# TensorE's weight tiles moved to another start address: a two-layer residual kernel with its fp32r tiles in two groups

## The chip, the cores and the metric

The kernel runs on one core of one Trainium2 chip. The metric is the device time of one execution in microseconds (us); a lower time is better. The kernel before took 208.57 us, the median of three runs (208.47 to 208.72).

## The reference

Eight sequences of 256 tokens with 256 features pass through two residual layers, all in float32.

```
x = x + L0(x)      # wi (1024x256), relu, wo (256x1024); each with a common and an expert low-rank term
                   #   hidden = relu(x wi' + 2 (x A') B');  out = hidden wo' + 2 (hidden A2') B2'
                   #   the expert's factors (rank 16, beside rank 16 in common) are chosen per sequence
x = x + L1(x)      # fc1 (1024x256) + bias, gelu (exact), then
                   #   192 outputs from the shared fc2 and 64 from the sequence's expert, each + bias
```

## The kernel before

**Numbers in two parts.** The matrices and the activations are float32. Each is split into a high part, rounded to the type fp32r by ScalarE (a copy into a tile named `..._hi`), and a low part, which VectorE makes by subtracting the high part from the float32 value (`..._lo`). TensorE then forms three products, high x high, high x low and low x high (`products`, L340 to L342). A matrix of 128 rows and 128 columns is the stationary operand of each product, and the activations move through it: 512 columns (a pair of sequences) or 256 columns (one sequence). I call a matmul with 512 moving columns wide, one with 256 narrow. Every matmul has a weight load of its own ahead of it, also where the matrix is the same as in the matmul before.

**Stages.** Sequences are handled in four pairs. Per pair: `a_base` (L374, L378, L382) multiplies by `wi`; `unit_low` (L409, L411) and `a_experts` (L396) add the low-rank term; relu fills `h`. For the first pair `unit_b0` multiplies by `w2_hi` and `w2_lo`. For each later sequence `fold` (L454) builds the expert's own second matrix from its factors `f2`, and `unit_bh` (L471, wide: high and low half of `h` side by side) and `unit_bl` (L482, narrow) multiply by it. `unit_c` (again L340 to L342, output `ps_c`) is `fc1`, gelu fills a ring of four slots `g_hi` and `g_lo`, and `unit_d0` (wide) and `unit_d1` (narrow) are `fc2` (output `ps_d`, at the very end also `ps_w`).

**Order.** Each engine's order of work is written out by hand, unit by unit, and semaphores tie the engines together. Transfers are issued from SyncE's queue in a written order too, but for two at the start that ScalarE issues.

**Where tiles lie.** `sb(...)` reserves a tile per partition, one after the other in the order of the calls. The allocator rounds each size up to a multiple of 32 bytes. `idx_sb` starts at 16512, a multiple of 64, and the raw tiles behind it keep to multiples of 64 up to `expert_raw`. That tile takes 4104 bytes, rounded up to 4128, so `bias1_sb` (32 bytes) starts at 32 past a multiple of 64 and `bias2_sb` (4 bytes, rounded to 32) at a multiple of 64. All fp32r tiles follow, from `x_hi` (byte 55584) to `g_lo`. Each of them has a size that is a multiple of 512 bytes. So every one of them, weights and moving operands alike, starts at 32 past a multiple of 64, and at the same remainder (288) of 512. Behind them `zero` and `scratch` (4 bytes, rounded to 32) bring `w_sum`, `g_full` and `x1` back to multiples of 64. The slices that the matmuls read begin at multiples of 512 bytes within a tile (those of `a1` 512, those of `h`, `x` and `g` 1024 or 2048), so the remainder of 64 of the tile is that of each operand.

Two tiles have both roles. `f2` holds the stationary and the moving factor of `fold`. `g_hi` and `g_lo` are mostly moving, but for the first pair they hold weights: the low-rank factors `a2` (L429) and `b2` (L439).

Of the kernel before, what the change touches and what calls it, by code (L numbers as in the profile page):

```python
# [5 lines left out]
P = 128  # L6
B, T, D = 8, 256, 256
# [5 lines left out]
DC = D // P  # L13
FC = F // P
# [3 lines left out]
T2 = 2 * T  # L18
FACW = F + D
K2 = 3 * RANK  # L20
F2W = D + P
# [4 lines left out]
def program(nc, x, a1_table, b1_table, ab2_table, f2_table, experts_in, wi, wo, fc1, fc2, bias1, bias2, idx, out):  # L26
    f32, f32r, i32 = mybir.dt.float32, mybir.dt.float32r, mybir.dt.int32
# [3 lines left out]
    with ExitStack() as ctx:  # L31
        def sb(name, shape, dt=f32):
            return ctx.enter_context(nc.sbuf_tensor(name, shape, dt))
# [17 lines left out]
        f2_raw = sb("f2_raw", [P, FACW])  # L51
        expert_raw = sb("expert_raw", [P, 2 * (FC * PART + 1)])
        bias1_sb = sb("bias1_sb", [P, FC])
        bias2_sb = sb("bias2_sb", [P, 1])


        x_hi, x_lo = (sb(f"x_{s}", [P, DC, T2], f32r) for s in ("hi", "lo"))
        wi_hi, wi_lo = (sb(f"wi_{s}", [P, NJ, DC * FJ * P], f32r) for s in ("hi", "lo"))
        a1 = sb("a1", [P, 2, DC, P], f32r)
        low = sb("low", [P, T2], f32r)  # L60
        b1 = sb("b1", [P, 2, F], f32r)
        f2 = sb("f2", [P, FACW], f32r)
        w2_hi, w2_lo = (sb(f"w2_{s}", [P, NJ, FJ * D], f32r) for s in ("hi", "lo"))
        h = sb("h", [P, FC, 2, T2], f32r)
        h_hi, h_lo = h[:, :, 0, :], h[:, :, 1, :]
        fc1_hi, fc1_lo = (sb(f"fc1_{s}", [P, FC, D], f32r) for s in ("hi", "lo"))
        fc2_hi, fc2_lo = (sb(f"fc2_{s}", [P, FC, F2W], f32r) for s in ("hi", "lo"))
        x1_hi, x1_lo = (sb(f"x1_{s}", [P, DC, T2], f32r) for s in ("hi", "lo"))
        g_hi, g_lo = (sb(f"g_{s}", [P, RING, T2], f32r) for s in ("hi", "lo"))

# [1536 lines left out]
```

## Time and profile before

| | us |
|---|---|
| runs | 208.57 median (208.47 to 208.72) |
| the profiled execution | 208.53 |
| its span, first to last instruction | 206.8 |
| TensorE matmul busy | 202.6 |
| TensorE weight load busy | 173.4 |
| VectorE busy | 139.9 |
| ScalarE busy | 117.6 |

The profiled execution took 208.53 us, 1.7 us more than its span: that much lies outside the first and last instruction. The busy time of matmuls overlaps, because a matmul is still leaving the array while the next one enters. What a matmul costs is therefore the step from its start to the start of the next one, and not its duration.

### The profile page before, as it was taken

The page shows a single profiled execution, that of the slowest core. Times are in us where ns is not written, and L with a number is a line of the kernel's source. Part 1 is how long each engine was busy: PE and PEld are TensorE (multiplying, and loading weights), DVE is VectorE, ACT ScalarE, POOL GpSimd, SP SyncE. Part 2 cuts the span into 40 slices and gives each one's busy share as a digit, 9 for nine tenths or more (in the row PEclk, how much of TensorE's full clock was granted, in tenths as well). Part 3 has the DMA queues.
Part 4 walks back from the last instruction along what each step waited for, and adds up shares of the span by engine and source line. Part 5 has one row for each costly group of instructions (what it writes and reads, how often), then busy time and mean ns, then how long its engine had stood idle before and what let it go on. Part 6 is the DMA issues. An engine that isn't in the chain of part 4 may idle for free.

```text
span 206.8 us, 3071 instructions
## 1 busy us (share of the span) xinstructions
PE 202.6 (98%) x1085; PEld 173.4 (84%) x1085; DVE 139.9 (68%) x226; ACT 117.6 (57%) x193; POOL 0.2 (0%) x4
## 2 busy tenths in 40 slices
PE   7999999999999999999999999999999999999994
PEld 2788888888888898888888898888889988988894
DVE  0678996889787598686484878669477566526602
ACT  3579954858767356359293783056673536277700
POOL 0000000000000000000000000000000000000000
PEclk9999999999999999999999999999999999999999
DMA  5789742049000451160006050300105000001102
GB/s 181 280 269 356 256 142 77 0 161 286 10 0 0 125 189 41 60 172 28 0 0 200 10 195 0 100 0 0 50 0 157 0 0 0 3 0 51 52 0 101
DMA packets 8753, 18.35 MB, mean 89 GB/s; under 512 B 2274, under 2 KB 2786, under 8 KB 8610
## 3 DMA queue, kind: packets, MB, share of 16 engines
q1 hardware_dynamic: 8592, 18.04, 26.9%
q8 instruction: 8, 0.13, 0.3%
q10 hardware_dynamic: 146, 0.13, 0.3%
q14 instruction: 7, 0.06, 0.1%
HBM read 16.07 MB, written 2.10 MB: 88 GB/s over the span
## 4 chain that ended last, share of the span: by engine, by line
PE 96%; DMA 2%; ACT 0%; DVE 0%; issue 0%
PE ps_b L471 11%; PE ps_c L340 7%; PE ps_c L341 7%; PE ps_c L342 7%; PE ps_d L341 7%; PE ps_d L340 7%; PE ps_d L342 7%; PE ps_a L374 6%; PE ps_a L378 6%; PE ps_a L382 6%; PE ps_b L482 6%; PE ps_a L396 3%; PE ps_w L454 3%; DMA x_raw<-x_dram 2%; PE ps_c L429 2%; PE ps_w L342 1%
## 5 line engine op out<-in xcount | busy, mean ns | idle before, releaser
L1258 DVE TENSOR_TENSOR g_lo<-g_full,g_hi 128x512 fp32r<-128x512 f32 x28 | 19.1, 689 | 13.3 <-ACT g_hi L944 13.1
L915 ACT ACTIVATE w_hi<-w_sum 128x512 fp32r<-128x512 f32 x24 | 14.8, 627 | 22.9 <-DVE w_sum L1238 14.4
L934 ACT ACTIVATE g_full<-ps_c,bias_sb 128x512 f32<-128x512 f32 x32 | 21.9, 685 | 9.2 <-PE ps_c L342 9.2
L925 ACT ACTIVATE h<-ps_a 128x512 fp32r<-128x512 f32 x26 | 15.2, 599 | 20.1 <-PE ps_a L396 18.3
L341 PE MATMUL ps_d<-g_lo,fc_hi 128*128 128x256 f32 (+1 forms) x80 | 25.7, 321 | 0.0
L340 PE MATMUL ps_d<-g_hi,fc_hi 128*128 128x256 f32 (+1 forms) x80 | 25.7, 321 | 0.0
L471 PE MATMUL ps_b<-h,w_hi 128*128 128x512 f32 x96 | 25.6, 390 | 0.0
L342 PE MATMUL ps_d<-g_hi,fc_lo 128*128 128x256 f32 (+1 forms) x80 | 25.6, 320 | 0.0
L341 PE MATMUL ps_c<-x_lo,fc_hi 128*128 128x512 f32 x64 | 25.0, 391 | 0.0
L340 PE MATMUL ps_c<-x_hi,fc_hi 128*128 128x512 f32 x64 | 25.0, 391 | 0.0
L342 PE MATMUL ps_c<-x_hi,fc_lo 128*128 128x512 f32 x64 | 24.9, 389 | 0.0
L1238 DVE SCALAR_TENSOR_TENSOR w_sum<-ps_w,wo_raw 128x512 f32<-128x512 f32 x24 | 16.5, 688 | 11.5 <-PE ps_w L454 11.4
L1252 DVE SCALAR_TENSOR_TENSOR h<-ps_a,h 128x512 fp32r<-128x512 f32 x26 | 17.4, 687 | 8.6 <-ACT h L925 8.5
L374 PE MATMUL ps_a<-x_hi,wi_hi 128*128 128x512 f32 x52 | 20.5, 394 | 0.0
L378 PE MATMUL ps_a<-x_lo,wi_hi 128*128 128x512 f32 x52 | 20.4, 391 | 0.0
L471 PEld LDWEIGHTS ps_b<-h,w_hi 128*128 128x128 f32 x96 | 17.6, 188 | 3.3
L382 PE MATMUL ps_a<-x_hi,wi_lo 128*128 128x512 f32 x52 | 20.2, 389 | 0.0
L944 ACT ACTIVATE g_hi<-g_full 128x512 fp32r<-128x512 f32 x28 | 17.7, 633 | 3.1 <-PE ps_d L342 1.7
L1247 DVE TENSOR_TENSOR w_lo<-w_sum,w_hi 128x512 fp32r<-128x512 f32 x24 | 16.2, 687 | 3.6 <-PE ps_b L482 3.0
L342 PEld LDWEIGHTS ps_d<-g_hi,fc_lo 128*128 128x128 f32 x80 | 15.2, 190 | 1.1
L340 PEld LDWEIGHTS ps_d<-g_hi,fc_hi 128*128 128x128 f32 x80 | 15.2, 191 | 0.9
L341 PEld LDWEIGHTS ps_d<-g_lo,fc_hi 128*128 128x128 f32 x80 | 15.2, 191 | 0.9
(151 smaller groups left out, 369.2 us busy)
## 6 DMA issues: line engine op xcount, KB each, us to landing
b_raw<-b_dram SPq DMA_DIRECT2D x7, 512.0 KB, 3.3
f_raw<-f_dram SPq DMA_DIRECT2D x6, 480.0 KB, 4.4
expert_raw<-experts_in_dram SPq DMA_DIRECT2D x8, 256.5 KB, 3.2
x_raw<-x_dram SPq DMA_DIRECT2D x8, 256.0 KB, 3.9
out_dram<-x SPq DMA_DIRECT2D x7, 256.0 KB, 2.1
wo_raw<-wo_dram SPq DMA_DIRECT2D x4, 256.0 KB, 4.5
raw<-fc_dram SPq DMA_DIRECT2D x1, 1024.0 KB, 7.4
raw<-wi_dram SPq DMA_DIRECT2D x3, 256.0 KB, 4.3
```

The lines of the kernel that those rows point to most:

```text
L340: pe.matmul(acc, w[0], v[0], start=start, stop=False, skip_group_check=True)
L341: pe.matmul(acc, w[0], v[1], start=False, stop=False, skip_group_check=True)
L342: return pe.matmul(acc, w[1], v[0], start=False, stop=stop, skip_group_check=True)
L374: pe.matmul(a_bank(p, i)[:, :], wi_hi[:, j, w], x_hi[:, c, :], start=c == 0, stop=False, skip_group_check=True)
L378: pe.matmul(a_bank(p, i)[:, :], wi_hi[:, j, w], x_lo[:, c, :], start=False, stop=False, skip_group_check=True)
L382: pe.matmul(a_bank(p, i)[:, :], wi_lo[:, j, w], x_hi[:, c, :], start=False, stop=False, skip_group_check=True)
L471: mm = pe.matmul(ps_b[:, :].rearrange("p (s t) -> p s t", s=2), w2_hi[:, j, w], h[:, k, :, u * T:(u + 1) * T], start=k == 0, stop=False, s ...
L934: act.activation(g_full[:, k % 2, :], ps_c[k % 2][:, :], ACT.Gelu, bias=bias1_sb[:, k:k + 1])\
L944: act.activation(g_slot(q, k)[0], g_full[:, k % 2, :], ACT.Copy).then_inc(g_rounded, 1)
L1238: dve.scalar_tensor_tensor(out=w_sum[:, n % 2, :], in0=ps_w[:, :], scalar=ALPHA, in1=wo_raw[:, j, :], op0=ALU.mult, op1=ALU.add).then_inc( ...
L1252: dve.scalar_tensor_tensor(out=h_lo[:, i, :], in0=a_bank(p, i)[:, :], scalar=0.0, in1=f(h_hi[:, i, :]), op0=ALU.max, op1=ALU.subtract).the ...
L1258: dve.tensor_tensor(lo, g_full[:, k % 2, :], f(hi), ALU.subtract).then_inc(g_ready, 1)
```

## The change

The fp32r tiles are reserved in another order. First come all tiles that are stationary operands: `wi`, `a1`, `b1`, `f2`, `w2`, `fc1`, `fc2`. They begin right behind `bias1_sb`, at byte 55552, a multiple of 64. Since their sizes are multiples of 512 bytes, each starts at a multiple of 64. Then comes `bias2_sb`, which takes 32 bytes, and behind it the tiles that move: `x`, `low`, `h`, `x1`, `g`, each at 32 past a multiple of 64, as before. The tiles behind `g_lo` stay where they were. `f2` now begins at a multiple of 64 in both of its roles; the weights that lie in `g_hi` and `g_lo` (L429, L439) still begin at 32 past one. No instruction, wait, transfer or size is changed.

```diff
         bias1_sb = sb("bias1_sb", [P, FC])
-        bias2_sb = sb("bias2_sb", [P, 1])
-
-
-        x_hi, x_lo = (sb(f"x_{s}", [P, DC, T2], f32r) for s in ("hi", "lo"))
+
+
         wi_hi, wi_lo = (sb(f"wi_{s}", [P, NJ, DC * FJ * P], f32r) for s in ("hi", "lo"))
         a1 = sb("a1", [P, 2, DC, P], f32r)
-        low = sb("low", [P, T2], f32r)
         b1 = sb("b1", [P, 2, F], f32r)
         f2 = sb("f2", [P, FACW], f32r)
         w2_hi, w2_lo = (sb(f"w2_{s}", [P, NJ, FJ * D], f32r) for s in ("hi", "lo"))
+        fc1_hi, fc1_lo = (sb(f"fc1_{s}", [P, FC, D], f32r) for s in ("hi", "lo"))
+        fc2_hi, fc2_lo = (sb(f"fc2_{s}", [P, FC, F2W], f32r) for s in ("hi", "lo"))
+        bias2_sb = sb("bias2_sb", [P, 1])
+        x_hi, x_lo = (sb(f"x_{s}", [P, DC, T2], f32r) for s in ("hi", "lo"))
+        low = sb("low", [P, T2], f32r)
         h = sb("h", [P, FC, 2, T2], f32r)
         h_hi, h_lo = h[:, :, 0, :], h[:, :, 1, :]
-        fc1_hi, fc1_lo = (sb(f"fc1_{s}", [P, FC, D], f32r) for s in ("hi", "lo"))
-        fc2_hi, fc2_lo = (sb(f"fc2_{s}", [P, FC, F2W], f32r) for s in ("hi", "lo"))
         x1_hi, x1_lo = (sb(f"x1_{s}", [P, DC, T2], f32r) for s in ("hi", "lo"))
         g_hi, g_lo = (sb(f"g_{s}", [P, RING, T2], f32r) for s in ("hi", "lo"))
```

## Rows read from the trace of the kernel before

**Rows 1.** The page: span, busy times of the engines, granted clock, chain that ended last.

```profile
span 206.8 us, 3071 instructions
...
PE 202.6 (98%) x1085; PEld 173.4 (84%) x1085; DVE 139.9 (68%) x226; ACT 117.6 (57%) x193; POOL 0.2 (0%) x4
...
PEclk9999999999999999999999999999999999999999
...
PE 96%; DMA 2%; ACT 0%; DVE 0%; issue 0%
```

**Rows 2.** Waits of TensorE: engine, output, line, releaser; us in total, times, longest.

```profile
PE ps_a L533 <- DVE zero L1335: 1.0, 1, 1.0
PE ps_w L349 <- ACT x_hi L844: 0.4, 1, 0.4
```

**Rows 3.** Timeline of TensorE, last 25 us: start us, us, what; single instructions.

```profile
181.74 0.39 PE L340 MATMUL ps_c<-x_hi,fc_hi 128*128 128x512 f32 x1
...
198.06 0.28 PE L340 MATMUL ps_d<-g_hi,fc_hi 128*128 128x256 f32 x1
198.18 0.28 PE L341 MATMUL ps_d<-g_lo,fc_hi 128*128 128x256 f32 x1
198.29 0.28 PE L342 MATMUL ps_d<-g_hi,fc_lo 128*128 128x256 f32 x1
...
203.69 0.28 PE L342 MATMUL ps_w<-h,fc_lo 128*128 128x256 f32 x1
```

**Rows 4.** Groups by line and shape, TensorE matmuls: xcount, busy us, mean ns, idle.

```profile
L471 PE MATMUL ps_b<-h,w_hi 128*128 128x512 f32 x96 | 25.6, 390 | 0.0
...
L341 PE MATMUL ps_d<-g_lo,fc_hi 128*128 128x256 f32 x52 | 14.7, 283 | 0.0
...
L482 PE MATMUL ps_b<-h,w_lo 128*128 128x256 f32 x96 | 14.7, 282 | 0.0
...
L439 PE MATMUL ps_w<-g_lo 128*128 128x256 f32 x2 | 0.4, 280 | 0.0
```

**Rows 5.** Timeline of TensorE where narrow matmuls end and wide ones begin.

```profile
179.56 0.28 PE L342 MATMUL ps_d<-g_hi,fc_lo 128*128 128x256 f32 x1
179.68 0.40 PE L340 MATMUL ps_d<-g_hi,fc_hi 128*128 128x512 f32 x1
...
181.06 0.39 PE L340 MATMUL ps_d<-g_hi,fc_hi 128*128 128x512 f32 x1
```

**Rows 6.** Chain in order of time: start us, us, what; eight wide ones twice, eight narrow.

```profile
78.50 1.81 PE ps_b L471 x8
...
83.82 1.84 PE ps_b L471 x8
85.66 0.95 PE ps_b L482 x8
```

**Rows 7.** One line's weight loads: duration ns min/median/max; L411, then L409.

```profile
L411 PEld LDWEIGHTS ps_a<-x_lo,a x16: 161/162/165, 9.7 to 122.2; 128*96 128x96 f32 x16
...
L409 PEld LDWEIGHTS ps_a<-x_hi,a x16: 187/188/192, 9.5 to 122.1; 128*128 128x128 f32 x16
```

**Rows 8.** Timeline of TensorE, `unit_low` (96 and 128 columns in turn) between narrow ones.

```profile
74.41 0.28 PE L409 MATMUL ps_a<-x_hi,a 128*128 128x256 f32 x1
...
75.36 0.40 PE L454 MATMUL ps_w<-f 96*128 96x256 f32 x2
```

**Rows 9.** Groups by line and shape, VectorE.

```profile
L1252 DVE SCALAR_TENSOR_TENSOR h<-ps_a,h 128x512 fp32r<-128x512 f32 x26 | 17.4, 687 | 8.6 <-ACT h L925 8.5
L1238 DVE SCALAR_TENSOR_TENSOR w_sum<-ps_w,wo_raw 128x512 f32<-128x512 f32 x24 | 16.5, 688 | 11.5 <-PE ps_w L454 11.4
L1247 DVE TENSOR_TENSOR w_lo<-w_sum,w_hi 128x512 fp32r<-128x512 f32 x24 | 16.2, 687 | 3.6 <-PE ps_b L482 3.0 <-ACT w_hi L915 0.2
```

## The prediction

> **What bounds the kernel now.** I read the page first, then TensorE's waits, then its timeline step by step. The page shows a TensorE that is busy for 98% of the span, at the full granted clock (the higher level, 2.4 GHz) in every slice, and a last chain that is 96% TensorE [rows 1]. The reader is to see in the waits that nothing holds it up: 1.0 us at the very start and 0.4 us for the first rounded tile, and no further wait [rows 2]. From the first real matmul at 5.4 us to the last one at 203.7 us TensorE is the path. An edit that moves no instruction can therefore change the time in one way above all: by changing the steps from matmul to matmul.
>
> Those steps are regular. Between 181.74 and 198.06 us stand 72 wide matmuls, so a wide step is 16.32 / 72 = 0.2267 us. Between 198.18 and 203.69 us lie 46 narrow steps of 5.51 us in all, 0.1198 us each [rows 3]. At 2.4 GHz and one column per cycle 512 columns are 213.3 ns and 256 are 106.7 ns. Both steps are thus 13 ns longer than their columns. That surplus is what an address could be paying for.
>
> How many steps there are comes from the groups by shape. The 23 narrow groups, of which the first, one in the middle and the last stand in [rows 4], hold 436 matmuls; nine more are the warm-up, and the other 640 of the 1085 are wide. 640 x 0.2267 + 436 x 0.1198 = 145.1 + 52.2 = 197.3 us, against 198.3 us from 5.4 to 203.7. The missing 1 us is mostly in the passages from narrow to wide: at 179.68 the first six wide steps take 1.38 us, where six settled ones take 1.36 [rows 5], and eight `unit_bh` matmuls take 1.84 us behind narrow ones but 1.81 us behind wide ones [rows 6]. There are 37 such passages in the timeline; at 0.02 to 0.03 us each they hold 0.7 to 1.1 us.
>
> **The change part by part.** It adds and removes no instruction. What it does is move start addresses, and I cost it by operand.
>
> *Weights, from 32 past to a multiple of 64.* A load of 96 columns takes 162 ns and one of 128 takes 188 ns [rows 7]. The 32 columns more cost 26 ns, or 0.81 ns per column, so the reading of 128 columns is 104 ns (up to 107 with the rounding of the rows). The narrow step is 120 ns. If the load is read in pieces of 64 bytes (16 columns), 128 columns that start on a piece are 8 pieces and those that start in the middle of one are 9. Nine pieces of 13.3 ns are 120 ns, exactly the narrow step; eight are 106.7 ns. The difference between 96 and 128 columns is two pieces in either case, as measured. Under this reading the narrow matmuls wait for their weight loads, and wide ones do not, since their columns last longer than a load. A sign of it is that the first narrow step behind wide ones is shorter, 0.11 to 0.12 us in the timeline (198.06 to 198.18, then 198.29), and only then settles at 0.120 [rows 3]: half a wide step is 113.3 ns, which I take as what 256 moving columns need by themselves. With the ninth piece gone a narrow step would be 113.3 ns: 436 x (119.8 - 113.3) = 2.8 us. Some 40 of those steps are short already, which leaves 2.6 us. The passages to wide steps, which come from a load that has fallen behind, would go too: 0.7 to 1.1 us, 0.9 in the middle. The sum is 3.5 us, from 208.53 to 205.0 us. The profiled execution stands 0.04 us below the median of the runs, so the median would be 205.0 to 205.1.
>
> *What speaks against that value.* In `unit_low` loads of 96 and 128 columns take turns, and its eight steps last 0.95 us, 118.8 ns each [rows 8]. If the loads set the step, the pair of a nine-piece (120 ns) and a seven-piece load (93 ns, so the moving 113.3 rules) would average 116.7 ns, 0.93 us for eight. The rows lie nearer to another reading: the surplus of 13 ns comes from each load, in proportion to its columns, whatever the width of the matmul. That fits wide steps as well, whose 13 ns the pieces of a load do not explain. So the lower bound of this part is that nothing is gained, and the upper bound is the whole surplus on all matmuls: the columns alone, (640 x 512 + 436 x 256) / 2.4 GHz = 183.0 us, against 198.3, a gain of 15.3 us.
>
> *Against any effect.* VectorE reads and writes tiles of both kinds. `sum_w` takes `wo_raw` into `w_sum`, both at multiples of 64, in 688 ns; `lo_w` reads and writes tiles at 32 past one in 687 ns, and the relu part 687 ns [rows 9]. A piece more would be one part in 32 of 512 columns, 20 ns, and is not there. TensorE need not behave as VectorE does, but this is the nearest row for a start in the middle of 64 bytes, and it says nothing is paid.
>
> The page "SBUF — State Buffer" of the Trainium skill (section Specifications) gives cachelines of 16 bytes, and 32 past a multiple of 64 is a whole number of those. Its section "Who interferes with whom" gives TensorE one read port for the moving operand and one for the weights and has it wait for no one. By both the sum would be zero and the time 208.5 us. No row here shows an aligned operand of TensorE, so none agrees or disagrees.
>
> The page "TensorE: Matmul & The Clock Gate" of the Trainium skill (section "Back-to-back issue gap") gives N/2.4 + 2.5 ns for a step, 215.8 and 109.2 ns; the measured steps are 11 ns longer. If alignment is the whole difference, an estimate by that page is 640 x 10.9 + 436 x 10.6 ns = 11.6 us less, or 196.9 us.
>
> *What moves* stays at 32 past a multiple of 64, so its own cost stays. What does change is the distance between the two streams that TensorE reads side by side: before, both began at the same remainder of 64, now 32 bytes apart. If they meet at shared places in the memory, the number of meetings may fall or rise. The rows show that this number isn't fixed: the six steps behind 179.68 are longer than settled ones [rows 5].
>
> *`f2`* is aligned in both roles, 48 narrow matmuls of `fold`; *`g` as weights* stays (16 wide, 4 narrow), too few to count: 20 x 13 ns = 0.3 us at most. *`bias2_sb`* is read by four VectorE instructions that are off TensorE's path. VectorE and ScalarE write the moved tiles; by [rows 9] that costs nothing, and their busy shares of 68% and 57% [rows 1] would cover a few ns each. Transfers land in raw tiles, none of which moves, except 0.5 KB of `bias2_sb`.
>
> *What a faster TensorE meets.* VectorE and ScalarE have 67 and 89 us of idle time in the span [rows 1], but they work in a written order and TensorE may begin to wait for single tiles. I leave that at nothing for 3.5 us, since TensorE has no wait in the middle now [rows 2]; for a gain of 10 us or more, part of it would come back.
>
> **The rivals.**
>
> 1. *Nothing changes, 208.5 us.* The 13 ns belong to each load of fp32r weights wherever it starts. For it: VectorE's rows [rows 9] and `unit_low` [rows 8]. Against it: the coincidence of nine pieces with 120 ns. Any address effect under 0.4 us counts here.
> 2. *The surplus goes on wide matmuls too.* A straddled piece stops the moving stream, so 13 ns fall on 1076 matmuls. For it: the surplus is equal on wide and narrow steps [rows 3]. Against it: nothing shows that the start address makes it. The floor is 208.5 - 15.3 = 193.2 us; with some waits for ScalarE and VectorE, 194 to 201, middle 197.
> 3. *The streams collide more, slower.* With 32 bytes between the two starts a settled wide step becomes what the disturbed ones are now, 1.38 / 6 = 0.230 us [rows 5]: 640 x 3.3 ns = 2.1 us, 210.6 us. At most I allow a second surplus as large as the present one, 640 x 13.3 ns = 8.5 us, 217 us; in the middle it is some 212 us, since no row has a wide step near 0.240. It decides from 0.6 ns per wide step (0.4 us / 640). For it: such steps occur. Against it: they settle back to 0.2267 within six matmuls, as if the streams found a distance of their own.
>
> **How the numbers follow.** The forecast case, in which weight loads stop setting the narrow step, has a chance of 0.30, with its own range of 203.8 to 207.5. Nothing changes: 0.29. The surplus goes on wide ones too: 0.18. Slower: 0.23. Less than 0.2% (0.4 us) either way is about what a measurement can't tell from no change. So faster has 0.48, same 0.29, slower 0.23. The time is that of the first case, 205.0 us. The range of 8 in 10 runs from 197.3, in the middle of rival 2 (about 0.09 is below), to 211.5, nearly the middle of rival 3 (0.11 is above).
>
> **What would show each step.** In the profile after: narrow steps of 113 ns from 198 us on, with wide steps still 0.2267 and the passage behind narrow ones gone, show the forecast case; 120 and 227 ns unchanged show rival 1; wide steps near 0.216 show rival 2; wide steps of 0.23 and more, rival 3. The weights in `g_hi` (L429) are a check within the kernel: they should keep the old step while the others change. `fold` (L454) tells whether the moving operand's start matters: if its step falls below that of the other narrow ones, it does. The prediction is wrong if the surplus is one of moving columns, of loads at any address, or of the distance between the streams.

## The result and the profile after

The changed kernel takes 211.29 us (median of 4 runs, 210.71 to 211.64) against 208.55 us of the kernel before (4 runs, 208.47 to 208.72). The ratio is 1.0123 with a 95% interval of 1.0106 to 1.0140: 1.2% slower. The time lies inside the predicted range, but on the other side of no change; the case that happened is rival 3.

The page of the changed kernel, to be set against [rows 1]:

```profile
span 209.9 us, 3071 instructions
...
PE 205.6 (98%) x1085; PEld 173.0 (82%) x1085; DVE 139.6 (67%) x226; ACT 117.3 (56%) x193; POOL 0.2 (0%) x4
...
PEclk9999999999999999999999999999999999999999
...
PE 96%; DMA 2%; ACT 0%; DVE 0%; issue 0%
```

The span is 3.1 us longer. The instructions are the same, TensorE's matmuls are busy 3.0 us longer, and its weight loads, VectorE and ScalarE are within 0.4 us of what they were. The chain that ended last is still 96% TensorE. TensorE's waits answer to [rows 2] one by one:

```profile
PE ps_a L533 <- DVE zero L1335: 1.0, 1, 1.0
PE ps_w L349 <- ACT x_hi L844: 0.4, 1, 0.4
```

So no wait was added. What grew is the step from matmul to matmul. TensorE's timeline of the changed kernel at its end (start, duration, what; single instructions), beside [rows 3, 5]:

```profile
182.41 0.40 PE L340 MATMUL ps_d<-g_hi,fc_hi 128*128 128x512 f32 x1
...
201.31 0.28 PE L340 MATMUL ps_d<-g_hi,fc_hi 128*128 128x256 f32 x1
201.43 0.28 PE L341 MATMUL ps_d<-g_lo,fc_hi 128*128 128x256 f32 x1
...
206.79 0.28 PE L342 MATMUL ps_w<-h,fc_lo 128*128 128x256 f32 x1
```

The first of these matmuls stands at 179.68 in the kernel before [rows 5], the second at 198.06 and the last at 203.69 [rows 3]. Between the first two lie 81 wide steps: 18.38 us before, 18.90 after, or 226.9 and 233.3 ns each. Between the second and the last lie 47 narrow ones: 5.63 us before, 5.48 after, or 119.8 and 116.6 ns. Wide steps became 6.4 ns longer, narrow ones 3.2 ns shorter. This comparison of three lines is used for every whole kernel below.

Over the whole kernel the differences are smaller, because the passages of before had already some longer wide steps and some shorter narrow ones. The means of all ordinary steps from 9.5 us on (without two or three wide ones of more than 250 ns) are 228.2 (before) and 233.2 ns (after) for wide ones and 119.4 and 117.5 for narrow ones. Some 630 wide steps x 5.0 ns = +3.2 us; 435 narrow ones x 1.9 ns = -0.8 us. The remaining 0.7 us is mostly at the start. The same view of the changed kernel there:

```profile
5.46 0.79 PE L349 MATMUL ps_w<-x_hi,wi_hi 128*128 128x512 f32 x1 [0.45 <-ACT x_hi L844]
6.05 0.63 PE L349 MATMUL ps_b<-x_hi,wi_hi 128*128 128x512 f32 x1
6.47 0.62 PE L349 MATMUL ps_w<-x_hi,wi_lo 128*128 128x512 f32 x1
6.90 0.43 PE L349 MATMUL ps_b<-x_hi,wi_lo 128*128 128x512 f32 x1
...
9.03 0.40 PE L374 MATMUL ps_c<-x_hi,wi_hi 128*128 128x512 f32 x1
```

Two steps of 0.43 us follow a first one of 0.59; 0.427 us is also the step of the warm-up matmuls ahead of them, and what 512 columns take at the lower level, 1.2 GHz. The same L374 stood at 8.32 us before, so 0.7 us is lost here, nearly all of it in the first three steps. The reason is the clock. The trace's record of the full granted clock begins 6.96 us after the first instruction here, and at 5.22 us in the kernel before, just ahead of its first real matmul. The views read 1.00 all the same, because they take the time ahead of that record for full clock. This isn't the change: below, the kernel of e2, which has the old steps, begins much the same way (record from 6.72 us), and the one of e3, which has the new ones, doesn't (3.80 us). It is a difference between executions, and it makes up some 0.6 us of the 3.1 here. The steps alone give 2.4 us.

The passages from narrow to wide are gone. The chain of the changed kernel, same pieces as [rows 6]:

```profile
80.19 1.87 PE ps_b L471 x8
...
82.76 0.94 PE ps_b L482 x8
...
85.57 1.87 PE ps_b L471 x8
87.43 0.93 PE ps_b L482 x8
```

Eight wide matmuls took 1.81 us behind wide ones and 1.84 behind narrow ones; now it is 1.87 behind either. VectorE's groups by shape, beside [rows 9], show 686 and 687 ns as before:

```profile
L1252 DVE SCALAR_TENSOR_TENSOR h<-ps_a,h 128x512 fp32r<-128x512 f32 x26 | 17.4, 686 | 9.0 <-ACT h L925 8.9
L1238 DVE SCALAR_TENSOR_TENSOR w_sum<-ps_w,wo_raw 128x512 f32<-128x512 f32 x24 | 16.5, 687 | 11.7 <-PE ps_w L454 11.7
```

### The profile page after: what moved, and what is told of

Read it like the earlier page. It is cut to its first block, busy times and chain, and to the rows that moved or that the text cites. A ratio compares the mean times of both kernels' runs of the same rounds, so it can differ in the third digit from the quotient of the medians.

```text
span 209.9 us, 3071 instructions
## 1 busy us (share of the span) xinstructions
PE 205.6 (98%) x1085; PEld 173.0 (82%) x1085; DVE 139.6 (67%) x226; ACT 117.3 (56%) x193; POOL 0.2 (0%) x4
## 4 chain that ended last, share of the span: by engine, by line
PE 96%; DMA 2%; ACT 0%; DVE 0%; issue 0%
PE ps_b L471 11%; PE ps_c L340 7%; PE ps_c L341 7%; PE ps_c L342 7%; PE ps_d L342 7%; PE ps_d L340 7%; PE ps_d L341 7%; PE ps_a L374 6%; PE ps_a L378 6%; PE ps_a L382 6%; PE ps_b L482 5%; PE ps_a L396 3%; PE ps_w L454 3%; DMA x_raw<-x_dram 2%; PE ps_c L429 2%; PE ps_w L340 1%
## 5 line engine op out<-in xcount | busy, mean ns | idle before, releaser
L471 PE MATMUL ps_b<-h,w_hi 128*128 128x512 f32 x96 | 26.1, 395 | 0.0
L374 PE MATMUL ps_a<-x_hi,wi_hi 128*128 128x512 f32 x52 | 20.6, 396 | 0.0
```

The lines of the kernel that those rows point to most:

```text
L374: pe.matmul(a_bank(p, i)[:, :], wi_hi[:, j, w], x_hi[:, c, :], start=c == 0, stop=False, skip_group_check=True)
L471: mm = pe.matmul(ps_b[:, :].rearrange("p (s t) -> p s t", s=2), w2_hi[:, j, w], h[:, k, :, u * T:(u + 1) * T], start=k == 0, stop=False, s ...
```

## The experiments

Two theories stood against each other. *Distance*: what counts is where the weights start relative to the moving operand. *Own alignment*: a start at 32 past a multiple of 64, or at a multiple of 64, costs by itself on one of the two sides. A third possibility was the new order of the tiles.

**e1_order_only**: the order of the changed kernel (the weights first), with `bias2_sb` left ahead of the weights. All fp32r tiles then start at 32 past a multiple of 64, as before.

```diff
         bias2_sb = sb("bias2_sb", [P, 1])
...
-        x_hi, x_lo = (sb(f"x_{s}", [P, DC, T2], f32r) for s in ("hi", "lo"))
         wi_hi, wi_lo = (sb(f"wi_{s}", [P, NJ, DC * FJ * P], f32r) for s in ("hi", "lo"))
...
         fc2_hi, fc2_lo = (sb(f"fc2_{s}", [P, FC, F2W], f32r) for s in ("hi", "lo"))
+        x_hi, x_lo = (sb(f"x_{s}", [P, DC, T2], f32r) for s in ("hi", "lo"))
+        low = sb("low", [P, T2], f32r)
+        h = sb("h", [P, FC, 2, T2], f32r)
```

> The tiles in the order of the change, but bias2_sb ahead of the weights, so that weights and moving operands all start at 32 past a multiple of 64 again. If the remainder of 64 is the cause, by whatever mechanism, this is the kernel before: wide step 0.2267 us, narrow step 0.120 us, 208.5 us. If the new order itself (the larger distances between the tiles) is the cause, it stays at 0.2333 and 0.1167 us and about 211 us.

Measured: 208.82 us, ratio 1.0005 (0.9991 to 1.0018). TensorE's timeline of e1:

```profile
179.61 0.40 PE L340 MATMUL ps_d<-g_hi,fc_hi 128*128 128x512 f32 x1
...
198.00 0.28 PE L340 MATMUL ps_d<-g_hi,fc_hi 128*128 128x256 f32 x1
...
203.63 0.28 PE L342 MATMUL ps_w<-h,fc_lo 128*128 128x256 f32 x1
```

18.39 / 81 = 227.0 ns and 5.63 / 47 = 119.8 ns, the steps of before. The order alone does nothing; what is left of the change is the 32 bytes by which the weights moved.

**e2_both_at_0**: the order of before, all fp32r tiles at multiples of 64, so both groups aligned and no distance between them.

```diff
         bias1_sb = sb("bias1_sb", [P, FC])
-        bias2_sb = sb("bias2_sb", [P, 1])
...
         g_hi, g_lo = (sb(f"g_{s}", [P, RING, T2], f32r) for s in ("hi", "lo"))
+        bias2_sb = sb("bias2_sb", [P, 1])
```

> The order of the kernel before, with bias2_sb behind g_lo: weights and moving operands all at a multiple of 64. Theory distance (the step depends only on how far the two streams are apart, modulo 64): as the kernel before, 0.2267 and 0.120 us, 208.5 us. Theory weights alone (a weight load that starts at a multiple of 64 makes the wide step longer and the narrow one shorter): as the changed kernel, 0.2333 and 0.1167 us, 211 us. Theory moving pieces (a moving operand that starts within a piece of 64 bytes pays for it, and aligned weights were only half of the repair): below both, wide 0.220 or less, 204 us or less.

Measured: 208.61 us, ratio 1.0010 (0.9987 to 1.0033). The timeline of e2:

```profile
180.19 0.40 PE L340 MATMUL ps_d<-g_hi,fc_hi 128*128 128x512 f32 x1
...
198.57 0.28 PE L340 MATMUL ps_d<-g_hi,fc_hi 128*128 128x256 f32 x1
...
204.21 0.28 PE L342 MATMUL ps_w<-h,fc_lo 128*128 128x256 f32 x1
```

18.38 / 81 = 226.9 and 5.64 / 47 = 120.0 ns, while everything starts 0.5 us late (180.19 for 179.68), the slow start seen above. The 120.0 and the 119.8 ns differ only by the rounding of the two starts. Alignment to 64 bytes, on both sides at once, is worth nothing.

**e3_w32_m0**: the mirror of the change. The weights lie at 32 past a multiple of 64 and what moves at multiples of 64; each side has the other's alignment, with 32 bytes between them again. The order is that of e1.

```diff
         fc2_hi, fc2_lo = (sb(f"fc2_{s}", [P, FC, F2W], f32r) for s in ("hi", "lo"))
+        pad0 = sb("pad0", [P, 1])
+        x_hi, x_lo = (sb(f"x_{s}", [P, DC, T2], f32r) for s in ("hi", "lo"))
+        low = sb("low", [P, T2], f32r)
...
         g_hi, g_lo = (sb(f"g_{s}", [P, RING, T2], f32r) for s in ("hi", "lo"))
+        pad1 = sb("pad1", [P, 1])
```

> The order of the change, weights at 32 past a multiple of 64, moving operands at a multiple of 64: the mirror of the change. Theory distance: 32 bytes apart again, so as the changed kernel, 0.2333 and 0.1167 us, 211 us. Theory weights alone: as the kernel before, 0.2267 and 0.120 us, 208.5 us. Theory moving pieces: wide 0.220 or less with the narrow step still at 0.120 us, about 205 us.

Measured: 211.09 us, ratio 1.0110 (1.0082 to 1.0139). Its timeline (lines stand two higher than before):

```profile
181.52 0.40 PE L342 MATMUL ps_d<-g_hi,fc_hi 128*128 128x512 f32 x1
...
200.42 0.28 PE L342 MATMUL ps_d<-g_hi,fc_hi 128*128 128x256 f32 x1
...
205.91 0.28 PE L344 MATMUL ps_w<-h,fc_lo 128*128 128x256 f32 x1
```

18.90 / 81 = 233.3 and 5.49 / 47 = 116.8 ns: the steps of the changed kernel, with the alignments exchanged. Together with e2 this decides for the distance, as far as starts at multiples of 32 go.

**e4_probe_64** and **e5_probe_dist** measure the step by itself. Behind the kernel before they add series of 24 matmuls each, into two banks of PSUM in turn that nobody reads afterwards; nothing of the computation is left out. Every series has the same weights, `w2_hi`, in four slices in turn, and takes its moving columns from `h`; only the two starts, the bank (and in some the widths) differ. Here is one series of 32 bytes' distance, from e5 (its call is one line in the kernel):

```diff
+            for r in range(24):  # N 512 M 128 weights at 32 moving at 64
+                pe.matmul(ps_c[1][0:128, 0:512], wt[:, 16 + (r % 4) * 128:16 + (r % 4) * 128 + 128],
+                          mv[:, 24:536], start=True, stop=True)
```

> The kernel before, and behind its last matmul 32 series of 24 matmuls on a free bank, each series with its own start of weights and moving operand (0, 16, 32 or 48 past a multiple of 64), wide and narrow; its time has no meaning, only the settled step of each series has. Theory distance: 16 pairs fall into four values by the difference of the two starts, the pair 32/32 at 0.2267 and 0.120, the pair 0/32 at 0.2333 and 0.1167 as in the kernels. Theory weights alone: the value follows the start of the weights and is the same for all four starts of the moving operand. Theory moving pieces: the lowest values stand where the moving operand is at 0.

> The kernel before with 30 series of 24 matmuls behind its last one; weights always at 32 past a multiple of 64. Twelve wide and six narrow series with the moving operand 0 to 480 bytes further modulo 512, and loads of 96, 64 and 32 columns at distance 0 and 32. Theory distance modulo 64: every wide series at distance 64, 128, 192, 256, 384, 448 stands at 0.2267 and those at 32, 96, 160, 480 at 0.2333 us. A larger period, such as 128 or 256, would set some of them apart. Theory collisions (the load's reads stop the moving stream): the surplus over 0.2133 us shrinks with the columns of the load, so at distance 0 the wide step is 0.2233 with 96 columns, 0.220 with 64 and 0.2167 with 32. Rival, a fixed price of a change of weights: the surplus is 13.3 ns for any number of columns.

e4 took 341.23 us, e5 340.17 us (one execution each, so only the steps are read). The numbers below are means of the last 15 steps of a series, in ns. In e4 both starts go through the four multiples of 16 in a piece of 64 bytes:

```
wide        moving at 0    16     32     48      narrow   0      16     32     48
weights 0      226.7  231.5  233.3  233.5             120.0  120.0  116.7  118.4
       16      233.2  233.3  226.7  232.5             118.1  118.3  117.3  118.3
       32      233.2  233.3  226.7  231.5             118.1  116.9  120.0  118.7
       48      233.3  226.7  226.7  230.1             122.9  119.7  118.4  118.2
```

For starts at multiples of 32 the table is that of e2, e3, before and after: 226.7 and 120.0 with equal starts, 233.2 and 117 to 118 with 32 bytes between. With starts in 16s the distance doesn't order them: equal starts at 16 give 233.3 and at 48 give 230.1, while 16 and 32 give 226.7 and 32 and 48 give 231.5. So "distance" is a summary of what was measured at multiples of 32, and not yet a rule for all starts.

In e5 the weights stay at 96 past a multiple of 256 (`w2_hi` at 32 past one, and 16 columns further) and the moving start goes away from them. The timeline of e5; each line is a series of 24, at 0, 32, 64, 128, 256 and 288 bytes of distance:

```profile
203.88 5.65 PE L841 MATMUL ps_c<-h,w_hi 128*128 128x512 f32 x24
209.37 5.77 PE L843 MATMUL ps_c<-h,w_hi 128*128 128x512 f32 x24
214.97 5.67 PE L845 MATMUL ps_c<-h,w_hi 128*128 128x512 f32 x24
...
226.09 5.76 PE L849 MATMUL ps_c<-h,w_hi 128*128 128x512 f32 x24
...
242.91 5.62 PE L855 MATMUL ps_c<-h,w_hi 128*128 128x512 f32 x24
248.37 5.77 PE L857 MATMUL ps_c<-h,w_hi 128*128 128x512 f32 x24
```

The duration includes the 0.17 us by which the last matmul outlasts its step. In steps: 0 gives 226.9, 32 gives 233.3, 64 gives 228.9, 96 to 192 give 233.3 to 234.3, 256 gives 226.7 again and 288 gives 233.3 again; 384, 448 and 480 give 232.3 to 233.3. So 256 and 288 bytes repeat 0 and 32 exactly, and the distance counts modulo 256 bytes, not 64; 128 and 384 (233.6 and 232.3) agree less well. The bank isn't the cause: distances 0 and 256 write to different banks, and so do 32 and 288. Narrow: 0 and 256 give 120.0, 32 and 64 give 117.8, 128 gives 118.7, 480 gives 118.1.

The same run tests the theory behind "what speaks against that value", a surplus from the load in proportion to its columns. With 128, 96, 64 and 32 columns loaded, a wide step at distance 0 takes 226.9, 230.1, 229.7 and 231.6 ns, and at 32 bytes 233.3, 233.4, 230.8 and 232.3. A smaller load makes no wide step shorter at distance 0. With narrow steps it is otherwise. These are the series at distance 0 with 128, 96, 64 and 32 columns loaded:

```profile
270.74 3.04 PE L865 MATMUL ps_c<-h,w_hi 128*128 128x256 f32 x24
...
321.13 2.95 PE L889 MATMUL ps_c<-h,w_hi 128*96 128x256 f32 x24
...
326.72 2.89 PE L893 MATMUL ps_c<-h,w_hi 128*64 128x256 f32 x24
...
332.30 3.04 PE L897 MATMUL ps_c<-h,w_hi 128*32 128x256 f32 x24
```

Their steps are 120.0, 116.0, 113.3 and 120.0 ns (at 32 bytes 117.8, 116.7, 119.2 and 117.3). Down to 64 columns a smaller load does shorten the narrow step, and with 32 columns it is back at 120.0. A load that sets the step, or a surplus in proportion to it, would make the last one the shortest. So the theory fails, but the load does have a part in the narrow step that no run explains.

**e8_dist128** tests the period in the whole kernel. All fp32r tiles lie at 32 past a multiple of 64, as before and as in e1, but in the order of e1 with 128 bytes between the groups.

```diff
         fc2_hi, fc2_lo = (sb(f"fc2_{s}", [P, FC, F2W], f32r) for s in ("hi", "lo"))
+        pad0 = sb("pad0", [P, 32])
+        x_hi, x_lo = (sb(f"x_{s}", [P, DC, T2], f32r) for s in ("hi", "lo"))
```

> e1_order_only with 128 bytes of padding between the weights and the moving operands: all still start at 32 past a multiple of 64, but 128 bytes apart modulo 256. Theory distance modulo 64: as the kernel before, wide step 0.2267, narrow 0.120 us, 208.6 us. Theory distance modulo 256, as the series behind the kernel show: wide step 0.2325 to 0.2335, narrow 0.1187 us, 3.5 us more for the wide ones and 0.3 less for the narrow, 211.5 to 212 us.

Measured: 211.26 us, ratio 1.0111 (1.0081 to 1.0141). The timeline of e8 (lines one higher than before):

```profile
182.01 0.40 PE L341 MATMUL ps_d<-g_hi,fc_hi 128*128 128x512 f32 x1
...
200.91 0.28 PE L341 MATMUL ps_d<-g_hi,fc_hi 128*128 128x256 f32 x1
...
206.48 0.28 PE L343 MATMUL ps_w<-h,fc_lo 128*128 128x256 f32 x1
```

18.90 / 81 = 233.3 and 5.57 / 47 = 118.5 ns. Remainders of 64 that are all equal don't help where those of 256 differ.

**e10_probe_types** asks what kind of matmul has the effect, with series as in e4 and e5.

```diff
+            for r in range(24):  # bf16 N 512 distance 32
+                pe.matmul(ps_c[1][:, 0:512], wb[:, 128 + (r % 4) * 128:256 + (r % 4) * 128],
+                          mb[:, 144:656], start=True, stop=True)
```

> The kernel before with 24 series of 24 matmuls behind its last one. fp32r with 512, 384 and 256 columns at distance 0, 32, 64 and 128; the same weights each time; the moving columns in two halves that lie 2 KB apart, as in h; and bfloat16 with 512 and 256 columns. Theory fixed price per change of weights at distance 0: 13.3 ns over the columns at 512, 384 and 256 alike (0.2267, 0.1733, 0.120 us). Rival, a price per column (one in 16): 0.2267, 0.170 and 0.1133 us unless a load is the bound. At distance 32 the surplus is 3/32 of the columns at every width: 0.2333, 0.175, 0.1167 us. If the stops come from the two streams of four-byte columns, bfloat16 has at most half of the surplus and depends less on distance; if from the change of weights, it has the same 13 ns.

One execution, 310.18 us. The timeline of e10: fp32r with 512 columns at 0 and 32 bytes, with 384 at 0 and 32, then bf16 with 512 at 0 and 32 and with 256 at 0:

```profile
204.39 5.63 PE L843 MATMUL ps_c<-h,w_hi 128*128 128x512 f32 x24
209.85 5.77 PE L845 MATMUL ps_c<-h,w_hi 128*128 128x512 f32 x24
...
226.53 4.33 PE L851 MATMUL ps_c<-h,w_hi 128*128 128x384 f32 x24
230.70 4.32 PE L853 MATMUL ps_c<-h,w_hi 128*128 128x384 f32 x24
...
276.76 5.35 PE L875 MATMUL ps_c<-h,w_hi 128*128 128x512 bf16 x24
281.95 5.34 PE L877 MATMUL ps_c<-h,w_hi 128*128 128x512 bf16 x24
...
297.49 2.78 PE L883 MATMUL ps_c<-h,w_hi 128*128 128x256 bf16 x24
```

```
step, ns              distance 0     32      64     128
fp32r 512 columns          226.7   233.3   228.9   232.3
fp32r 384                  173.3   173.3   173.3   176.0
fp32r 256                  120.0   117.7   117.8   118.7
bf16  512                  215.9   215.9   215.9   215.9
bf16  256                  109.1   109.1   109.1   109.1
```

At distance 0 an fp32r step is 13.3 ns above its columns for all three widths (213.3, 160.0, 106.7 ns). At 32 bytes the surplus is 20.0, 13.3 and 11.0 ns, so it isn't a fixed share of the columns. Loading the same slice each time changes nothing (226.7 and 233.3), nor do moving columns in two halves 2 KB apart (226.7 and 233.3). In bf16 the distance has no effect.

The page "TensorE: Matmul & The Clock Gate" of the Trainium skill (section "Back-to-back issue gap") gives N/2.4 + 2.5 ns for the gap at the higher level, for a matmul without the loads of a stream. That is 215.8 and 109.2 ns, and the bf16 series agree, although each of their matmuls has a load ahead of it. The fp32r series don't; there the measurement decides.

**A layout that uses both sides.** Wide steps are best at distance 0 and narrow ones at 32 bytes, so the two kinds should have different distances. With settled steps of 226.7 and 117.3 ns the gain could be 435 x 2 ns = 0.9 us.

**e6_mixed_a** gave `low` a start at a multiple of 64, put a gap of 8 columns into `f2`, split `fc2` into its first 128 and last 256 columns with the same gap, and padded the ends.

```diff
+GAP = 8
...
+        pad_a = sb("pad_a", [P, GAP])
...
+        low = sb("low", [P, T2], f32r)
...
+        fc2_hi = sb("fc2_hi", [P, FC * F2W + GAP], f32r)
+        pad_c = sb("pad_c", [P, GAP])
```

> The kernel before, with only narrow matmuls set 32 bytes apart from their moving operand: low to a multiple of 64 (a_experts, 64 matmuls), 8 columns of padding inside f2 between its moving and its stationary part (fold, 48), fc2 split into its first 128 columns, for the wide unit_d0, and its other 256 columns 32 bytes further, for the narrow unit_d1 (192). Two of the fc2 copies at the start are split in two, which costs ScalarE and VectorE 0.2 us each. Theory distance: these 304 narrow steps go from 119.4 to about 117.4 ns and all wide ones stay at their 0.2267 us, 0.6 us less, 207.9 us (ratio 0.997). Rival: the wide step follows the narrow ones around it, so that what the narrow ones give back is lost in the passages and nothing changes, or it grows.

Measured: 210.49 us, ratio 1.0075 (1.0051 to 1.0098), a miss. Wide steps average 231.3 ns and narrow ones 119.1. The pads kept the remainders of 64 but moved tiles modulo 256: `x1` and `g` stayed at 32, `fc1` and the first columns of `fc2_hi` came to 160, `fc2_lo` to 224. The wide matmuls of `fc1` and `fc2` thus lay at distances such as 128, for which e5 has 233.6 ns. I had taken the period to be 64. The distances are not all of it: `w2_hi` and `h` both came to 160, and `unit_bh` still averages 230.0 ns (228.2 before). Those matmuls stand between others at distance 128, and whether that or their start at 160 is the reason wasn't tested.

**e7_mixed_b** added `w2_lo` at a multiple of 64 to the same layout, for the narrow `unit_bl`.

```diff
+        w2_lo = sb("w2_lo", [P, NJ, FJ * D], f32r)
+        pad_b = sb("pad_b", [P, GAP])
+        w2_hi = sb("w2_hi", [P, NJ, FJ * D], f32r)
```

> As e6_mixed_a, and w2_lo at a multiple of 64 too: 96 more narrow matmuls (unit_bl) 32 bytes apart, but also 16 wide ones of unit_b0. Theory distance: 96 x 2 ns less and 16 x 6.7 ns more, 0.1 us less than e6_mixed_a, 207.8 us.

Measured: 210.64 us, ratio 1.0074 (1.0047 to 1.0102), a miss too, with the same distances among the wide ones (wide 231.5, narrow 118.6 ns).

**e9_mixed_c** does it modulo 256. The weights that mostly meet narrow moving operands lie at multiples of 256 right behind `bias1_sb`, and everything else at 32 past one. `fc2` becomes two pairs of tiles, which adds one instruction each on ScalarE and VectorE.

```diff
         bias1_sb = sb("bias1_sb", [P, FC])
+        a1 = sb("a1", [P, 2, DC, P], f32r)
+        b1 = sb("b1", [P, 2, F], f32r)
+        w2_lo = sb("w2_lo", [P, NJ, FJ * D], f32r)
+        fc2n_hi, fc2n_lo = (sb(f"fc2n_{s}", [P, FC, D], f32r) for s in ("hi", "lo"))
         bias2_sb = sb("bias2_sb", [P, 1])
...
+        fc2_hi, fc2_lo = (sb(f"fc2_{s}", [P, FC, P], f32r) for s in ("hi", "lo"))
```

> Weights that only narrow matmuls read (a1, b1, the last 256 columns of fc2 as a tile of their own, and w2_lo, which 16 wide matmuls of unit_b0 read as well) at a multiple of 256; all other weights and all moving operands at 32 past one. Unlike in e6_mixed_a and e7_mixed_b every wide matmul but those 16 is at distance 0 modulo 256. Theory distance modulo 256: 384 narrow steps go from 119.4 to about 117.3 ns, 0.8 us less, 16 wide ones cost 0.1 us, so 207.9 us (ratio 0.997), with settled wide steps at 0.2267 us. Rival, the padding was not to blame: wide steps between narrow ones of another distance don't settle, and it is slower than before by up to 2 us.

Measured: 208.40 us (12 runs, 208.00 to 209.18) against 208.71 (17 runs); ratio 0.9975 (0.9958 to 0.9992), 0.25% faster and the best of all. The timeline of e9:

```profile
180.41 0.40 PE L342 MATMUL ps_d<-g_hi,fc_hi 128*128 128x512 f32 x1
...
198.81 0.28 PE L342 MATMUL ps_d<-g_hi,fc2n_hi 128*128 128x256 f32 x1
...
204.29 0.28 PE L344 MATMUL ps_w<-h,fc2n_lo 128*128 128x256 f32 x1
```

18.40 / 81 = 227.2 and 5.48 / 47 = 116.6 ns: both good steps at once. Over the kernel wide steps average 228.9 ns (0.7 more than before) and narrow ones 117.4 (2.0 less), 435 x 2.0 - 630 x 0.7 = 0.4 us gained. The expectation had 0.7; it had no price for wide steps that must settle again behind narrow ones of another distance. TensorE also meets one wait of 0.3 us for gelu (`g_full`), which the kernel before doesn't have.

## Why the prediction was wrong

*What bounds the kernel* held. TensorE is the path, it has no wait in the middle, and an edit that moves only addresses acts through the steps.

*The forecast case* failed at the step "with the ninth piece gone a narrow step would be 113.3 ns", and it had no term for the distance between the two starts. In place of 3.5 us gained, wide steps cost 3.2 us more and narrow ones 0.8 less. In e2 the weights start on a piece of 64 bytes and a narrow step is 120.0. In the changed kernel, with the same weights' alignment, it is 116.6, but e3 has 116.8 with weights that straddle. The agreement of nine pieces x 13.3 ns with 120 ns was a coincidence: 106.7 + 13.3 ns is the surplus that wide steps have too. The first narrow step behind wide ones, which I took for a sign of the moving operand's own time, was no such thing; with a full load the narrow step at distance 0 has one surplus of 13.3 ns, like the wide one. A step of 113.3 ns does exist, in e5 with 64 columns loaded, but 96 columns, for which the forecast case has 113.3 too, gave 116.0, and 32 columns 120.0. The text had the right warning in the equal surplus of both widths, and weighed the coincidence above it.

*The passages* do vanish, as forecast (0.9 us), but not as a gain: wide steps behind narrow ones and settled ones are now equally long, 1.87 us for eight.

*The surplus from each load in proportion to its columns* falls too (e5: it doesn't shrink on wide steps, and on narrow ones only down to 64 columns). *The floor of 15.3 us*, the surplus on all matmuls (rival 2), isn't reached by any start tried: the shortest wide step of fp32r in e4, e5 and e10 is 226.7 ns, the shortest narrow one with a full load 116.7.

*Rival 1* has VectorE's rows for it [rows 9] and would have been right for e1 and e2, where each operand's own alignment changes or stays and the distance is kept. It is wrong here, as those rows can't speak of two streams read side by side. The page "SBUF — State Buffer" of the Trainium skill (sections Specifications and "Who interferes with whom"), with its cachelines of 16 bytes and its two read ports for TensorE, gave 208.5 us. Against e1, at 208.82 us, e3 and e8 measured 211.09 and 211.26 with nothing changed but the starts; so the step depends on something that the page doesn't have.

*Rival 3* is what happened, and the distance between the streams, on which it rests, is what e2 and e3 show. That the streams collide is not shown. Its first price was 640 x 3.3 = 2.1 us, 210.6 us; measured are 5.0 ns on some 630 wide steps. The disturbed steps of [rows 5] were thus the right kind of row but held only half of the effect (230 where 233.3 was measured). What it lacked was the narrow side, -1.9 ns x 435. The two give 208.5 + 3.2 - 0.8 = 210.9 us; the 0.4 us that are left to 211.29 are no more than what the start varies by between executions. This rival had a chance of 0.23; that the distance is the only thing that the change alters between the two streams was said in one paragraph and deserved more than a rival's share.

*The checks.* The weights in `g_hi` (L429) start 0 bytes from what moves, as before. They should have kept their step. In the changed kernel only one of each pair does: the steps are 236 and 227 ns in one pair and 227 and 235 in the next, a mean of 231.1 against 227.2 before. Their own distance didn't change, but that of their neighbours did, so a step depends on the matmuls around it too. `fold` (L454), both operands in `f2` and so at distance 0, takes 118.8 ns (119.8 before), where the other large groups of narrow ones, L482 and L396, take 117.2 and 117.8. I had meant it to tell whether the moving start matters. It lies between the 120.0 of distance 0 and the 117 of its neighbours and decides nothing. `unit_low` takes 0.93 us for its eight matmuls, which is what the forecast named for pieces of 64 bytes before the change [rows 8]. It is the narrow step of the distance, 8 x 117.

*What stays open.* Why an fp32r matmul has a surplus of 13.3 ns at distance 0, whether anything collides at other distances, why narrow ones gain by it, what the columns of the load do to them, and the pattern of starts in 16s. The probes show where it occurs, not what it is.

## What to carry to other kernels

Where TensorE runs fp32r matmuls back to back, look at the remainders modulo 256 bytes at which the weights and the moving operand start: equal ones for 512 moving columns (226.7 against 233.3 ns), 32 bytes apart for 256 (117 against 120), both with starts at multiples of 32. A small tile or pad between the groups can shift all of them, so check the addresses after every change of layout. When a surplus in the steps has the same size for all widths, an explanation that fits one width only is a coincidence until a measurement separates them.

## What the runs showed of the hardware

- An fp32r matmul's step depends on the distance between its two operands in a partition, with a period of 256 bytes where it was tried (e5: 0 and 256, 32 and 288): 226.7 to 234.3 ns for 512 columns, 116.7 to 120.0 for 256 (starts at multiples of 32; with starts in 16s the distance doesn't order them, e4), and next to nothing for 384 (173.3 at 0, 32 and 64 bytes, 176.0 at 128). In bf16 it is constant, 215.9 and 109.1 (e10).
- Fewer columns in the weight load don't shorten a wide fp32r step at distance 0: 226.9 ns with 128, 231.6 with 32. A narrow one goes 120.0, 116.0, 113.3 and 120.0 ns with 128, 96, 64 and 32 columns (e5).
- The moment at which the full clock is granted differs between executions: 3.80 us in the profiled execution of e3, 5.22 in the kernel before, 6.56 in e9 and 6.96 in the changed kernel. Where it came ahead of the first real matmul at some 5.4 us, the steps were 0.335 us and then 0.23; where it came behind, 0.59 and one or two of 0.427, the length at 1.2 GHz. It moves the end by some 0.5 to 0.6 us in a kernel of 209, more than what e9 gains.
